# New instruction orders, a one-row broadcast of the scalars and statistics columns in PSUM, in a two-layer gated transformer block on one core

**Trace summary.** One profiled execution on the slowest core, in us unless ns is written; L12 is line 12 of the kernel. 1 busy time (PEld: TensorE's weight loads), 2 busy tenths in 40 slices (PEclk: granted clock), 3 DMA queues, 4 the chain that ended last, 5 costly groups with the idle time before them and its releaser, 6 DMA issues.

```text
span 918.0 us, 13982 instructions
## 1 busy us (share of the span) xinstructions
PE 846.3 (92%) x4456; PEld 333.9 (36%) x4456; DVE 591.5 (64%) x846; ACT 448.6 (49%) x741; POOL 534.0 (58%) x235
## 2 busy tenths in 40 slices
PE   3789898969979999999999999999999988999998
PEld 2656564424424442222222222222222212444443
DVE  4657545988836756777876777787877731254621
ACT  4244435645521216666666667677676665021200
POOL 3544125974623334778878888888888788122100
PEclk9799899989989999999999999999999999999999
DMA  6899884322997521554454455445544433222232
GB/s 206 231 211 230 197 216 92 89 84 47 150 229 199 148 73 44 125 124 91 99 105 95 107 123 112 95 100 109 123 93 108 92 69 70 46 48 57 57 126 80
DMA packets 121673, 107.80 MB, mean 117 GB/s; under 512 B 86176, under 2 KB 106656, under 8 KB 117536
## 3 DMA queue, kind: packets, MB, share of 16 engines
q1 hardware_dynamic: 116160, 73.69, 31.8%
q0 software_dynamic: 4608, 33.56, 18.1%
q10 hardware_dynamic: 864, 0.00, 0.0%
HBM read 41.55 MB, written 12.58 MB: 59 GB/s over the span
## 4 chain that ended last, share of the span: by engine, by line
PE 60%; DVE 14%; DMA 7%; issue 7%; SPq 4%; DVEq 4%; ACT 2%; POOLq 1%; POOL 0%; ACTq 0%
PE sbank L1564 10%; PE sbank L1573 10%; PE mpair L1504 9%; DVE mx L1268 5%; DVEq L931 4%; PE sbank L1642 3%; PE sbank L1657 3%; PE sbank L1646 3%; PE sbank L1659 3%; PE sbank L1644 3%; PE sbank L1403 3%; PE sbank L1404 3%; PE sbank L1405 3%; DMA regD<-mT 2%; PE sbank L1583 2%
## 5 line engine op out<-in xcount | busy, mean ns | idle before, releaser
L1268 DVE TENSOR_REDUCE mx<-mpair 128x1 f32<-128x1024 f32 x256 | 301.0, 1215 | 86.6 <-PE mpair L1504 86.4
L873 ACT ACTIVATE regC<-sbank 128x512 f32<-128x512 f32 x512 | 279.7, 595 | 127.3 <-PE sbank L1564 126.6
L1564 PE MATMUL sbank<-regD 98*128 98x512 f16 x512 | 179.8, 388 | 11.9 <-DMA regD<-mT 6.0
L603 POOL TENSOR_TENSOR wraw<-regC 128x2048 f32<-128x2048 f32 x32 | 145.2, 4537 | 25.8 <-ACT regC L873 14.9
L1504 PE MATMUL mpair<-regD 96*128 96x512 f16 x512 | 156.3, 382 | 3.8 <-DVE mT L1278 3.5
L1573 PE MATMUL sbank<-regC,regD 128*32 128x512 f32 x1024 | 137.5, 609 | 1.0 <-ACT regC L873 1.0
L1564 PEld LDWEIGHTS sbank<-regD 98*128 98x128 f16 x512 | 46.3, 97 | 204.6 <-ACT regC L873 164.8
L603 POOL TENSOR_TENSOR regD<-regC 128x2048 f32<-128x2048 f32 x16 | 72.7, 4541 | 27.9 <-ACT regC L873 27.9
L603 POOL TENSOR_TENSOR tail<-regC 128x2048 f32<-128x2048 f32 x16 | 76.7, 4791 | 0.8 <-ACT regC L873 0.8
L1504 PEld LDWEIGHTS mpair<-regD 96*128 96x128 f16 x512 | 49.2, 99 | 55.7 <-DVE mT L1278 10.6
L496 POOL TENSOR_SCALAR xT_lo<-xT_lo,sc 128x1024 f32<-128x1024 f32 x16 | 29.5, 1846 | 65.9 <-DVE X L977 46.9
(11 more groups left out here) (170 smaller groups left out, 1264.9 us busy)
## 6 DMA issues: line engine op xcount, KB each, us to landing
regD<-wraw POOLq DMA_DIRECT2D x16, 1024.0 KB, 7.0
tail<-wraw POOLq DMA_DIRECT2D x16, 1024.0 KB, 7.0
xT_lo<-in_ctx SPq DMA_DIRECT2D x16, 512.0 KB, 5.1
wraw<-in_L_ffn_W_int SPq DMA_DIRECT2D x8, 512.0 KB, 4.4
X<-in_x SPq DMA_DIRECT2D x4, 1024.0 KB, 8.0
wraw<-in_L_xattn_Wq SPq DMA_DIRECT2D x8, 512.0 KB, 3.8
wraw<-in_L_xattn_Wo SPq DMA_DIRECT2D x8, 512.0 KB, 4.5
regD<-q_hi_scratch SPq DMA_DIRECT2D x32, 128.0 KB, 2.4
```

The costliest lines, as they stand in the source:

```text
L603: nc.gpsimd.tensor_tensor(p_sum[pr if pr < 3 else 1][:, :, :], probs[:, (2 * pr) % 4, :, :], probs[:, (2 * pr) % 4 + 1, :, :], ALU.add).th ...
L873: nc.scalar.activation(probs[:, kt % 4, h, :], bank[4 + h % 2], ACT.Exp, scale=SCALE).then_inc(s["exp_ok"], 1)
L1268: v.tensor_reduce(mx[m][:, bass.ds(n, 1)] if par is not None else mx[m][:, n:n + 1], slot[:, :, :], AX.XY, ALU.max).then_inc(s["mx_red"], 1)
L1564: pe.matmul(bank[4 + h % 2], kst[par][0:98, kt * P:(kt + 1) * P], qst[par][0:98, h * 512:(h + 1) * 512], start=True, stop=True).then_inc(s ...
```

**Old kernel.**

| | before |
|---|---|
| median of 3 runs | 915.27 us (914.51 to 922.08) |
| the profiled execution: time, span | 919.78 us, 918.0 us |
| granted TensorE clock, mean | 0.969 |
| TensorE matmuls busy | 846.3 us (92% of the span) |
| VectorE busy | 591.5 us (64%) |
| GpSimd busy | 534.0 us (58%) |
| ScalarE busy | 448.6 us (49%) |
| first quantizing operation of GpSimd begins | 14.84 us |
| load of `packed` / first query store issued (SyncE's queue) | 251.15 us / 265.47 us |

**Computes.**

```python
def fake_quant(x, s, z): return (clip(round(x / s + z), 0, 255) - z) * s
x = x + tanh(g_xattn[0]) * fake_quant(layernorm(x), s1, z1) @ fake_quant(ctx, s2, z2)       # (a)
h = layernorm(x); a = max(abs(h), axis=-1) / 127
W = W_int * scale_i32 / 2**24            # one scale for 64 columns
x = x + tanh(g_ffn[0]) * ((clip(round(h / a), -127, 127) * a) @ W.T + bias)                  # (b)
x = x + tanh(g_xattn[1]) * attention(layernorm(x) @ Wq, ctx @ Wk, ctx @ Wv) @ Wo             # (c)
x = x + tanh(g_ffn[1]) * float16(layernorm(x)) @ dequantize_fp4(packed, scales).T            # (d)
```

**Change tried.** The six scalars are loaded onto one row and spread over the 128 rows by a matmul with a row of ones; the zero points and reciprocal scales are ready by themselves, and the other constants are worked out later. TensorE takes the first V projections between the turns of the context blocks, and the orders of the loads, of ScalarE and of VectorE follow that. The first norm's output gets a second buffer and a second semaphore. In the norms of (b) and (c) some of the small columns lie in a PSUM bank, and the Newton step is written with fewer operations. `packed` (2 MB) is loaded through ScalarE's queue, and the first query stores are issued ahead of the loads of `Wo`.

```diff
@@ -160,12 +160,15 @@
         nat_hi = [X[:, 6, :].bitcast(F16)[:, 1024 * i:1024 * (i + 1)] for i in range(2)]
         nat_lo = [X[:, 7, :].bitcast(F16)[:, 1024 * i:1024 * (i + 1)] for i in range(2)]
         w2b = [r16[:, :], regD[:, 7168:8192]]
+        u16 = [r16[:, :], tail[:, 0:512].bitcast(F16)]
+        ones_row, small_row = y[0:1, 128:256], y[0:1, 0:8]
         r16s = [r16[:, :], kq_hi[:, :, :].rearrange("p a n -> p (a n)")]
         y_hi, y_lo = r16s
         AB = [(0, 1), (4, 5), (2, 3)]
         AB_OPS = ([("a", t) for t in range(5)] + [("b", 0), ("a", 5), ("b", 1), ("a", 6), ("b", 2), ("a", 7)]
                   + [("b", t) for t in range(3, T)])
 
+        ra_p, am_p, step_p, mr_p, rh_p = (bank[7][:, T * i:T * i + T] for i in range(5))
         acc_sb = y[:, 0:512]
         rsum_sb = y[:, 512:1024]
         sumT_sb = vtmp[:, 0:512]
...
@@ -273,7 +277,7 @@
 
             def xt1(t):
                 sp.wait_ge(s["ln1_ready"], t + 1)
-                sp.dma_start_transpose(xT_hi[:, :, bass.ts(t, P)], r16[:, :]).then_inc(s["xt1_ev"], 16)
+                sp.dma_start_transpose(xT_hi[:, :, bass.ts(t, P)], u16[t % 2]).then_inc(xt1_ev[t % 2], 16)
 
             def xt2(t):
                 sp.wait_ge(s["ln2_ready"], t + 1)
@@ -287,18 +291,18 @@
 
             load_ctx(0)
             load_wkv(2)
-            load_ctx(1)
             load_wkv(3)
-            load_ctx(2)
-            load_ctx(3)
+            for u in range(1, TB):
...
             load_wkv(1)
             load_ctx(4)
-            load_ctx(5)
             sp.dma_start(wscale[:, :, :], scale_i32.rearrange("(w p) b -> p w b", p=P)).then_inc(s["wsc_in"], 16)
             load_wint(0)
+            load_ctx(5)
+            sp.dma_start(X[:, 0:2, :], x_v[:, 0:2, :]).then_inc(x_in[0], 16)
             load_ctx(6)
-            sp.dma_start(X[:, 0:2, :], x_v[:, 0:2, :]).then_inc(x_in[0], 16)
+            load_wint(1)
             load_ctx(7)
 
             def after_wd(w):
@@ -313,10 +317,6 @@
                 ctx_turn(u + 1)
                 if c > 0:
                     store_k(c - 1)
-                if c == 0:
-                    load_wint(1)
-                else:
-                    after_wd(2 * c - 1)
                 if u + TB < U:
                     load_ctx(u + TB)
...
@@ -333,15 +333,14 @@
                 if c == 1:
                     sp.dma_start(X[:, 4:6, :], x_v[:, 4:6, :]).then_inc(x_in[1], 16)
                     sp.dma_start(scale4[:, :, :], scales4.rearrange("(w p) b -> p w b", p=P)).then_inc(s["sc4_in"], 16)
-                    sp.dma_start(biasB, bias.partition_broadcast(P)).then_inc(s["bias_in"], 16)
                 if u + TB < U:
                     load_ctx(u + TB + 3)
+                after_wd(2 * c + 1)
                 xt1(2 * c + 1)
             for i in range(2):
                 sp.wait_ge(cth[i], 16 * len(DMA_TURNED[i::2]))
                 sp.wait_ge(ctl[i], 16 * len(DMA_TURNED[i::2]))
             sp.dma_start(X[:, 6:8, :], x_v[:, 6:8, :]).then_inc(s["x_in2"], 16)
-            after_wd(5)
             store_k(NCH - 2)
             after_wd(6)
...
@@ -349,6 +348,8 @@
             after_wd(7)
             xt1(T - 1)
             store_k(NCH - 1)
+            sp.wait_ge(xt1_ev[1], 16 * (T // 2))
+            sp.dma_start(biasB, bias.partition_broadcast(P)).then_inc(s["bias_in"], 16)
 
             def next_wq(k):
...
@@ -363,12 +364,7 @@
                 next_wq(t + 2)
             xt2(6)
             xt2(7)
-            for t in range(6):
-                xt3(t)
-
-            sp.wait_ge(s["ab_mm"], 4 * T)
-            sp.dma_start(praw[:, :, :], packed.rearrange("(w p) j -> p w j", p=P)).then_inc(s["praw_in"], 16)
-            for t in range(6, T):
+            for t in range(T):
                 xt3(t)
 
...
@@ -398,12 +394,12 @@
                                  src[b, bass.ts(kv, HD), :]).then_inc(stg[par], 16)
                 sp.dma_start(vst[par], VS[b, kv, :, :]).then_inc(stg[par], 16)
 
-            next_wo(0)
-            next_wo(1)
             store_q(0, 0, 0)
             store_q(0, 1, 1)
+            next_wo(0)
             w2_turn(0)
             store_q(0, 2, 0)
+            next_wo(1)
             w2_turn(1)
...
@@ -504,7 +500,7 @@
                 pool.wait_ge(s["ln1_u"], t + 1)
                 nc.gpsimd.tensor_tensor(X[:, t, :], X[:, t, :], c2[:, t // TB, :], ALU.add).then_inc(s["x_c2"], 1)
 
-            pool.wait_ge(s["consts_ok"], 1)
+            pool.wait_ge(s["zp_ok"], 1)
             for u in range(U):
                 ctx_affine(u)
...
@@ -649,7 +645,7 @@
         def _(act):
             for i, (src, n) in enumerate([(g_xattn, 2), (g_ffn, 2), (x1s, 1), (x1z, 1), (x2s, 1), (x2z, 1)]):
                 col = [0, 2, 4, 5, 6, 7][i]
-                act.dma_start(sc[:, col:col + n], src.partition_broadcast(P)).then_inc(s["small_in"], 16)
+                act.dma_start(small_row[:, col:col + n], src.partition_broadcast(1)).then_inc(s["small_in"], 16)
 
             def wkv_high(n):
...
@@ -699,9 +695,9 @@
 
             def ln1_out(t):
                 act.wait_ge(s["ln1_q"], t + 1)
-                if t > 0:
-                    act.wait_ge(s["xt1_ev"], 16 * t)
-                nc.scalar.activation(r16[:, :], y[:, :], ACT.Identity, bias=NMZ,
+                if t >= 2:
+                    act.wait_ge(xt1_ev[t % 2], 16 * (t // 2))
+                nc.scalar.activation(u16[t % 2], y[:, :], ACT.Identity, bias=NMZ,
                                      accum_out=c1[:, t:t + 1]).then_inc(s["ln1_ready"], 1)
 
...
@@ -720,19 +716,20 @@
                     scale=1.0 / WS).then_inc(s["v_ev"], 1)
 
             turned_high(0, 0)
-            act.wait_ge(s["small_in"], 96)
+            wkv_high(2)
+            wkv_high(3)
+            turned_high(1, 2)
+            turned_high(2, 4)
+            act.wait_ge(s["sc_ok"], 1)
             nc.scalar.activation(sc[:, 8:12], sc[:, 0:4], ACT.Tanh).then_inc(s["gates_ok"], 1)
-            wkv_high(2)
-            turned_high(1, 2)
-            wkv_high(3)
-            turned_high(2, 4)
             turned_high(3, 6)
             wkv_high(0)
             wkv_high(1)
-            act.wait_ge(s["consts_ok"], 1)
 
             def c2_out(n):
...
@@ -745,11 +742,11 @@
                 turned_high(u, 6)
                 ctx_high(u + 1)
                 v_out(c, 0, first)
-                ln1_root(c)
                 v_out(c, 1, first)
+                v_out(c, 2, first)
                 wd_high(2 * c)
                 ctx_high(u + 2)
-                v_out(c, 2, first)
+                ln1_root(c)
                 ln1_affine(2 * c)
                 v_out(c, 3, first)
...
@@ -846,6 +843,9 @@
             ln3_root(2)
             y3_out(4)
             y3_out(5)
+            act.wait_ge(s["ab_mm"], 4 * T)
+            act.sem_inc(s["act_gate"], 1)
+            act.dma_start(praw[:, :, :], packed.rearrange("(w p) j -> p w j", p=P)).then_inc(s["praw_in"], 16)
             ln3_root(3)
 
...
@@ -934,20 +934,26 @@
             v.memset(MAG, MAGIC)
             v.memset(NMZ, -(MAGIC + ZC))
             v.memset(EPSC, EPS)
+            v.memset(ones_row, 1.0).then_inc(s["ones_ok"], 1)
             for i in range(3):
                 ins = v.memset(mx[i][:, :], 0.0)
             ins.then_inc(s["mx_zero"], 1)
 
+            def zero_points():
+                dve.wait_ge(s["small_mm"], 1)
+                v.tensor_scalar(sc[:, 0:8], bank[6][:, 0:8], 1.0, None, ALU.mult).then_inc(s["sc_ok"], 1)
+                d()
+                v.reciprocal(IS1, S1)
+                v.reciprocal(IS2, S2).then_inc(s["zp_ok"], 1)
+
             def consts():
                 dve.wait_ge(s["gates_ok"], 1)
-                v.reciprocal(IS1, S1)
-                v.reciprocal(IS2, S2)
                 v.tensor_tensor(AL, TX0, S1, ALU.mult)
                 v.tensor_scalar(NZ1, Z1, -1.0, ZC, ALU.mult, ALU.add)
                 v.tensor_scalar(NZ2, Z2, -1.0, ZC, ALU.mult, ALU.add)
                 v.tensor_scalar(BE, TF0, 1.0 / WS, None, ALU.mult)
                 v.tensor_scalar(GA, TX1, 1.0 / WS, None, ALU.mult)
-                v.tensor_scalar(NBE, TF0, -1.0 / WS, None, ALU.mult)
+                v.tensor_scalar(NBE, TF0, -0.5 / WS, None, ALU.mult)
                 d()
                 v.tensor_tensor(AL, AL, S2, ALU.mult)
                 v.tensor_tensor(KZZ, NZ1, NZ2, ALU.mult)
@@ -1073,22 +1079,22 @@
                 v.scalar_tensor_tensor(out=kq_lo[:, m, :], in0=bank[4 + m], scalar=1.0 / WS, in1=kq_hi[:, m, :],
                                        op0=ALU.mult, op1=ALU.subtract).then_inc(s["k_lo"], 1)
 
+            zero_points()
             turned_low(0, 0)
-            consts()
             wkv_low(2)
+            wkv_low(3)
             turned_low(1, 2)
             ctx_round(0)
-            wkv_low(3)
             turned_low(2, 4)
             ctx_round(1)
             turned_low(3, 6)
             wkv_low(0)
             ctx_round(2)
             wkv_low(1)
-            ctx_round(3)
```

(123 more changed lines are left out.)

**Outcome.** Faster: a run takes 3.9% less time than it did.

The changed kernel takes 881.18 us (879.65 to 882.67) against 915.97 us before (914.51 to 922.08): a ratio of 0.9609, 95% interval 0.9578 to 0.9641, or 34.8 us less.

| first matmul of | before, us | after, us | sooner by | won in the stage before |
|---|---|---|---|---|
| the V projections | 25.9 | 10.9 | 15.0 | 15.0 |
| the K projections | 45.7 | 25.3 | 20.4 | 5.4 |
| product (a), the front's end | 150.4 | 130.7 | 19.7 | -0.7 |
| the query projections | 244.8 | 218.9 | 25.9 | 6.2 |
| the row maxima beside batch 1's projections | 296.0 | 260.3 | 35.7 | 9.8 |

What follows compares the result with a forecast made beforehand. It took TensorE's waits for VectorE and context loads to hold the front, and VectorE to pace the query stage. Gains of 8, 4 and 4 us sum to 16, about 899 us, taken as 900, range 889 to 911 us.

Steps and rivals of the forecast that it cites:

- the three places: Stretches before 275 us expected to gain: the front 8 us, the query stage 4, the wait before the third query projection 4.
- The front, forecast 8 us: Front: V projections fill TensorE's waits and GpSimd quantizes earlier; under half of 17.7 us in four waits goes, 8 us.
- The new orders only move the waits: Rival: front stays bound by loads and transposes, 2 MB load slows transposes; 913 to 917 us; chance within 1% 0.19.
- The query stage, forecast 4 us: Query stage: small-column operations totalling 12.1 us shrink; part reappears elsewhere, part is off the path, leaving 4 us.
- three columns' operations, 12.1 us: Query stage, VectorE: the dropped operation 6.3 us, squares moving to PSUM 3.4 us, scale of (b) 2.4 us.
- sets the pace: Query stage: VectorE, busy for 88.68 us of 105, was said to set the pace.
- The end of the query stage, forecast 4 us: Before the third query projection: without stores behind a full queue and two weight loads, TensorE's wait shrinks by 4 us.
- Most of the 6.7 us wait: TensorE's wait on VectorE before the third query projection, 6.7 us, of which most should go, counted as 4 us.

**Why the prediction was wrong in size.**

It had the direction and the three places, and 16 us where 34.8 came; 881.2 lies below its range. The main cause of the outcome is that the front stage starts sooner. TensorE's first K projection moved from 45.7 to 25.3 us and the first product of (a) from 150.4 to 130.7. With the turns put first again and the scalars' path put back, and nothing else, the front's end went from 130.7 to 146.0 us and the time from 881.2 to 895.3. Undone at once with the other three parts (the second buffer, the end of the query stage, the norm columns), 31.6 of the 34.8 us were gone.

- **The front, forecast 8 us, measured 19.7.** This step failed. The prediction took TensorE's 17.7 us of waits for VectorE's low halves, granted under half of them, and put the rest of the stage at nothing, as loads and transposes stay. Measured, TensorE's idle time up to the first product of (a) fell by 11.6 us (31.1 to 19.5): the waits for the blocks' low halves went whole, those for context loads fell from 11.0 to 5.6 us, and new ones came. Its busy time fell by 8.1 us more (119.3 to 111.2), which had no term; up to the first K projection the granted clock was 0.85 before and 1.00 after. Two edits made this. One is TensorE's order: with the scalars' path as before and the V projections among the turns, the first V projection began at 16.9 us, with the turns put first too at 28.0. With the turns first alone the front ended 7.7 us later. The other is the scalars, which had no term of their own: their six loads over 128 rows let ScalarE go on at 13.0 us and GpSimd at 14.84, against 8.45 for GpSimd now, and everything behind them in these engines' orders waited too. With this alone put back the front ended 6.7 us later and the kernel took 888.6 us.
- **The second buffer, not mentioned.** ScalarE waited 24.3 us for transposes out of the single buffer. With one buffer again the kernel took 884.0 us, 2.8 more; the buffer alone in the kernel before brought it from 916.9 to 910.0 us. Waits of 24 us in all, of which a part lay on the path, were worth 3 to 7.
- **"The new orders only move the waits", the way to the other side.** In part this happened, and a larger gain hid it. The first chunk became slower, 34.0 us from its K projection to the next chunk's against 30.8, with a new wait of 7.9 us for the low half of a tile of W. With the whole start as before, the first chunk's order included, that chunk took 23.5 us, the front ended at 139.3 us and the kernel took 888.7 us. So 18.1 us of an earlier start left 8.6 at the front's end, and what the start is worth depends on that order: 15.3 us of front with the new order, 8.6 when both are put back. Whether the new start with the old order would be faster still is open. The same rival had the 2 MB load slow the transposes beside it. One transpose behind it took 5.55 us, but it had taken 5.42 before, so this was no new cost.
- **The query stage, forecast 4 us, measured 6.2.** The mechanism was half right. It counted three columns' operations, 12.1 us, and a third as gain. The dropped one went (6.3 us), and the scale of (b) fell from 2.4 to 0.5, but the squares took 4.5 us in PSUM against 3.4: moving only the result of an operation with two inputs in SBUF didn't free it from GpSimd. All small operations of the norms together fell from 23.6 to 15.1 us. These reached the time mainly through one wait of TensorE for VectorE in the middle of the stage, 7.9 us before and 2.7 after, which the prediction didn't name; that VectorE "sets the pace" was true there and not of the whole stage, in which TensorE was busy for 95.38 of 105 us. With columns and step as before that wait was 8.2 us, the stage took 94.6 us again and the kernel 888.1, 6.9 more.
- **The end of the query stage, forecast 4 us, measured 9.8.** The mechanism was right and the term too small. "Most of the 6.7 us wait" left out a second wait of 1.5 us and the lower clock after them (0.50 from 271 to 276 us). With the 2 MB load and the stores in their old places the stage was 6.9 us longer and the kernel took 887.5 us; the two waits were then 5.4 us and not 8.2, which leaves the other 2.9 us. With the other four parts put back too, the first wait was 6.8 us and the stage 8.3 us longer. Which of them made it so wasn't isolated.
- **Attention, 2.8 us in the profiled executions, was not forecast.** Its code is the same. The clock fell in other places: before, three stretches of 10 us show a granted clock of 0.83, after, one shows 0.66. The profiled execution before was 3.8 us above its median, so this is probably no part of the 34.8 us.

The Trainium skill, "SBUF — State Buffer", section "SBUF: two separate sides", bears on the query stage's list of operations: by its rule the squares, both of whose inputs are in SBUF, keep waiting for GpSimd wherever they write. This trace agrees, with 2.08 us for squares that ended with GpSimd's operation at 164.2 us. It would have taken the squares out of the 12.1 us, and so made the forecast of this stage smaller and not larger.

**What to carry to other kernels.**

Look at the first matmul of each kind before looking at waits: an engine's order can hold a projection back by 11 us (28.0 against 16.9 here) while the rows of waits name only what the turns ahead of it wait for. Six tiny loads that head three engines' orders cost 7.4 us. A wait's length is no price: 24 us of one engine's waits were worth 3 to 7 us, while TensorE's wait in the query stage, 5.5 us longer with the old columns, cost 6.9. After a wait the clock can be low: behind the one of 7.9 us eight matmuls of a turn took 1.94 us against 1.04 before it. Where GpSimd works beside VectorE, give VectorE's small operations of two inputs one that lies in PSUM; the place of the result alone didn't help them. One input in SBUF wasn't safe either: the dropped operation, on 2 or 4 columns from SBUF to SBUF, waited five times of six.

**What the runs showed of the hardware.**

- An operation of VectorE on 4 columns took 0.16 us or up to 2.2 us: with two inputs in SBUF it ended together with GpSimd's operation, three times within 0.03 us. So did an operation with one input and a result in SBUF, on 2 or 4 columns, five times within 0.03 us; on one column it took 0.15 us beside GpSimd.
- TensorE's clock after a thin stretch isn't the same from one schedule to another. The same code at the start of attention ran at 0.50, the lower level of 1.2 GHz, for about 6 us in the changed kernel, and at 1.00 where everything came 7.7 us later. Attention took 424.4 and 420.3 us; 3.3 of these 4.1 us were there 29 us into the stage. So a delay of 7.7 us cost 4.3.
- A DMA transpose soon behind a 2 MB load held its queue for 5.30 us, against mostly 1.2 to 1.5 and at most 3.3 for the others of this stage. It made no difference whether that load was on the same queue (5.42 us in the kernel before, 5.30 in the variant with the query stage's end as before) or on ScalarE's (5.55 us in the changed kernel):

```profile
224.85 0.58 SPq L371 DMA_DIRECT2D regD<-in_L_ffn_weight_packed  x1
226.32 5.30 SPq L288 DMA_TRANSPOSE xT_hi<-regR  x1
```

```profile
218.12 0.41 ACTq L848 DMA_DIRECT2D regD<-in_L_ffn_weight_packed  x1
221.31 5.55 SPq L288 DMA_TRANSPOSE xT_hi<-regR  x1
```
